# Graph attention on one core: factor loads behind the transposings, and the third Strassen unit one pass later

## The chip, the core and the metric

One NeuronCore of a Trainium2 chip runs the whole kernel. The metric is device microseconds of one execution, the median of the runs. The engines are TensorE (PE), VectorE (DVE), ScalarE (ACT), GpSimd (POOL) and SyncE (SP), which issues nearly all transfers (DMAs) here, in one queue, in the order of the code.

## The reference

x and the key and value inputs are 4096 x 512 in fp32, adj is 4096 x 4096.

```python
h = maximum(layernorm(x), 0)
q = h @ Wq.T + bq;  k = key @ Wk.T + bk;  v = value @ Wv.T + bv
scores = (q @ k.T) / 64 * adj
scores = where(abs(scores) < 1e-5, -1e9, scores)
out = x + (softmax(scores) @ v) @ Wm.T + bm
```

## The kernel before

Every number is split into a high and a low fp16 half, and a product is three fp16 matmuls (high by high, high by low, low by high; lines 873 to 875). Weights are folded, so that raw keys and values serve in place of k and v.

**Steps and passes.** The 4096 rows of x are 32 blocks of 128; the 4096 keys are 8 groups of 512. A *step* makes the scores of one block against one group (12 matmuls with 512 columns, or fewer, see below) and, for the tile of 11 steps ago, the values product (12 matmuls into R). 16 steps are a *pass*: two blocks against all groups. There are 16 passes, 0 to 15, and a tail. Every engine runs the same sequence of steps (`run`, line 520): passes 0 to FIRST - 1 written out, a loop up to pass 14, and pass 15 and the tail written out.

**Units.** From pass TWO_FROM on, two blocks by two key groups make a Strassen-Winograd *unit*: seven products of half size instead of eight, 42 matmuls instead of 48. A pass has two units from pass 3 on and three from THREE_FROM on. The right sides of the products are *factors* of the keys: B11, B21, B22 (raw quarters) and T1 to T4 (sums of quarters). They are made and stored in HBM (`key_factors`) in the first passes, 21 of them, 512 KB each, and read back into Kbuf in each pass. Four are *kept* in the core for two units (KEPT_TWO), four more for three (KEPT_THREE, in the place of key groups 2 and 3). The others go through three ring slots, 4, 5 and 6, each of which holds one factor and is loaded again when the product that reads it is done.

**Who needs which factor when.** In the first half of a pass: step 2 multiplies by (0, B11) from slot 4 and, after three of the four parts of its values product, by (0, B21) from slot 5; step 3 does so for unit 1 with (1, B11), slot 6, and (1, B21), slot 4; step 4 multiplies by T2 (kept), (0, T1), slot 5, and late in its values product by (0, B22), slot 6. With three units step 5 begins unit 2 with (2, B11) and ends with (2, B21); step 6 uses (1, T1) and (1, B22), step 7 (2, T1) and (2, B22). With two units step 5 is an ordinary step, and (1, B22) is needed in step 6. In the trace these are the groups `S<-Kbuf,qT` and `S<-Kbuf` of six matmuls, the second of a step after nine matmuls `R<-Vbuf,pT`; three more `R<-Vbuf,pT` end the step.

**The loads of SyncE.** *Start loads* (STARTS_TWO, STARTS_THREE) wait for the scores of the step before. *Inner loads* (INNER_TWO, INNER_THREE, lines 614 to 620; steps 2 to 4, or 2 to 6) wait for a unit product inside the step (`p1_mm`, `unit_mm`), since this frees the slot. Both are line 555. In a step of the first half they stand ahead of `load_probs` (line 591): the transposing of a tile of probabilities into pT (line 601, two slots), which waits for VectorE's low half (`p_lo`) and for the values product of the same step (`pv_done`). Then the adjacency tile of two steps later is loaded (line 539), when the step's scores have left PSUM (`z1_ready`). In steps 4 and 12 the finished output row is transposed into `ho` (`turn_out`, line 583): ahead of `load_probs` and the adjacency load. The output product of step 6 or 14 reads it, and ScalarE's copy into the same `row` buffer (line 1354, steps 5 and 14) waits until it has landed.

**Kept factors of three units.** They are loaded in steps 3 and 4 of the first pass with three units, two in each (line 678), and TensorE waits for them in step 7 (line 1075).

Of the kernel before, what the change touches and what calls it, by code (L numbers as in the profile page):

```python
# [25 lines left out]
def adjacency_attention(nc, x, adj, key, value, Wq, bq, Wk, bk, Wv, bv, Wm, bm, out):  # L26
# [34 lines left out]
    with ctx:  # L61
# [14 lines left out]
        ho = sb("ho", [P, 2, ND, P], fp16)  # L76
# [137 lines left out]

        FIRST_ORDER, SECOND_ORDER = [0, 1, 5, 7, 4, 3, 6, 2], [4, 2, 5, 3, 6, 0, 7, 1]
        FIRST_PROBS, SECOND_PROBS = [2, 3, 4, 5, 6, 7, 0, 1], [6, 7, 2, 3, 0, 1, 4, 5]
        UNIT, NU, MAKE_STEP, FIRST = 4, len(UNITS), 19, 5
        TWO_FROM, THREE_FROM = 3, 4
        RING_Q, MIX_Q = (4, 5, 6), 7
        KEPT_TWO = {(0, "T2"): 0, (0, "T3"): 1, (0, "T4"): 2, (1, "T2"): 3}  # L220
        KEPT_THREE = {(2, "T2"): -4, (2, "T3"): -3, (2, "T4"): -2, (1, "T3"): -1}
# [315 lines left out]
        def _(sp):  # L537
# [42 lines left out]
            INNER_TWO = {2: ((1, "B21"), 4), 3: ((0, "B22"), 6), 4: ((1, "B22"), 5)}  # L580
            INNER_THREE = {2: ((1, "B21"), 4), 3: ((0, "B22"), 6), 4: ((2, "B21"), 5), 5: ((1, "B22"), 4), 6: ((2, "B22"), 6)}

            def turn_out(s, rows):
                wait(sp, o_split, s.b - 1)
                sp.sem_inc(split_seen, 1)
                if s.has_next:
                    wait(sp, qp_done, s.b + 2)
                    sp.sem_inc(slot_seen, 1)
                sp.dma_start_transpose(ho[:, :, :, :].rearrange("p h s n -> p (h s) n"), rows).then_inc(o_in, 16)

            def load_probs(s):
                u = s.j - LAG_P
                wait(sp, p_lo, s.t - LAG_P + 1)
# [11 lines left out]
            def step(s):  # L605
                rows = row[:, :, :].rearrange("p h d -> p (h d)")
                if s.turned is not None and not (isinstance(s.t, int) and s.t < PASS):
                    h_T(s)
                starts = STARTS_THREE if s.three else STARTS_TWO
                if s.strassen and s.j in starts and (s.prefetch or s.j < 13):  # L610
                    sp.wait_ge(kt_stored, 16 * (2 * len(PIECES) if s.three else 32))
                    wait(sp, scores_done, s.t)
                    load_factor(*starts[s.j])
                inner = INNER_THREE if s.three else INNER_TWO
                if s.strassen and s.j in inner:
                    if s.j == 4 or s.j == 6:
                        wait(sp, unit_mm, 2 * s.before + s.j - 2)
                    else:
                        wait(sp, p1_mm, s.before + {2: 1, 3: 2, 5: 3}[s.j])
                    load_factor(*inner[s.j])  # L620
                if s.c == 4 and s.has_out and not last_out(s):
                    turn_out(s, rows)
                if s.early:
                    load_probs(s)
                if s.has_scores and s.more_adj:

                    wait(sp, z1_ready, s.t + 1)
                    sp.sem_inc(slot_seen, 1)
                    load_adj(s.b + (s.c + ADJ_SLOTS) // NC, group_at(s.i, s.j + ADJ_SLOTS), s.j % ADJ_SLOTS)
                if s.turned is not None and isinstance(s.t, int) and s.t < PASS:  # L630
                    h_T(s)
                if s.has_P and not s.early:
                    load_probs(s)
                if s.making is not None:
                    if s.making >= 0:
                        (w, t, part), half = PIECES[s.making // 2], s.making % 2
                        dst = kt[FACTORS.index((w, t)), :, :].rearrange("p (h s n) -> p h s n", h=2, s=2)
                        sp.wait_ge(kt_lo, s.making + 1)
                        sp.dma_start(dst[:, :, part, half * 256:(half + 1) * 256], tb[:, :, :]).then_inc(kt_stored, 16)
                if s.halves_q is not None:  # L640
                    wait(sp, q_split, s.halves_q - 1)
                    sp.sem_inc(split_seen, 1)
                    wait(sp, scores_done, NC * (s.halves_q - 2))
                    sp.sem_inc(slot_seen, 1)
                    sp.dma_start_transpose(qT[:, 1 - s.p, :, :, :].rearrange("p h s n -> p (h s) n"), rows).then_inc(q_in, 16)
                    if s.more_x:
                        sp.dma_start(xq[:, :], x[bass.ds(s.halves_q * P, P), :]).then_inc(x_in, 16)
                first_out = isinstance(s.t, int) and s.b == 2
                if s.c == first_out and s.has_out:
                    o = s.b - 2  # L650
                    if first_out:
                        in_pairs(sp, M // P - 2)
                    wait(sp, stored, 16 * o)
                    sp.dma_start(xr[:, :], x[bass.ds(o * P, P), :]).then_inc(x2_in, 16)
                if isinstance(s.t, int) and s.t < len(V_LOADS):
                    load_values(V_LOADS[s.t])
                if s.making is not None:
                    if s.making in range(1, 2 * 3 * NU, 2):
                        w, k = divmod(s.making // 2, 3)
                        factor, g, at = (("B11", UNITS[w][0], 0), ("B21", UNITS[w][0], 2), ("B22", UNITS[w][1], 2))[k]  # L660
                        raw = Kbuf[:, :].bitcast(fp16)[:, g * 2 * ND * CW:(g + 1) * 2 * ND * CW]\
                            .rearrange("p (h n) -> p h n", h=2)[:, :, at * CW:(at + 2) * CW]
                        sp.dma_start(kt[FACTORS.index((w, factor)), :, :].rearrange("p (h n) -> p h n", h=2), raw).then_inc(kb_stored, 16)
                if isinstance(s.t, int) and s.t in (43, 44, 45, 48):
                    k = (43, 44, 45, 48).index(s.t)
                    if k == 0:
                        sp.wait_ge(kb_stored, 16 * 3 * NU)
                        sp.wait_ge(x_step, chain_before(8))
                        sp.wait_ge(scores_done, 43)
                    sp.wait_ge(kt_stored, 16 * (28 if k == 3 else 16))  # L670
                    load_factor(list(KEPT_TWO)[k], k)
                if isinstance(s.t, int) and s.t in (49, 50):
                    if s.t == 49:
                        sp.wait_ge(x_step, chain_before(16))
                        sp.wait_ge(scores_done, 47)
                    for what, q in ([((0, "B11"), 4), ((0, "B21"), 5)], [((1, "B11"), 6)])[s.t - 49]:
                        load_factor(what, q)
                if isinstance(s.t, int) and s.i == THREE_FROM and s.j in (3, 4):
                    sp.wait_ge(kt_stored, 16 * 2 * len(PIECES))
                    sp.wait_ge(scores_done, s.t)  # L680
                    for what in list(KEPT_THREE)[2 * (s.j - 3):2 * (s.j - 2)]:
                        load_factor(what, KEPT_THREE[what])
                if s.c == 7 and s.has_out:
                    o = s.b - 2
                    if last_out(s):
                        for h in range(2):
                            sp.wait_ge(res_ready, o + 1 + h)
                            sp.dma_start(out[o * P:(o + 1) * P, h * 256:(h + 1) * 256], xr[:, h * 256:(h + 1) * 256]).then_inc(stored, 16)
                    else:
                        wait(sp, res_ready, o + 1)  # L690
                        sp.dma_start(out[bass.ds(o * P, P), :], xr[:, :]).then_inc(stored, 16)
# [178 lines left out]
        def _(pe):  # L870
# [184 lines left out]
            def step(s):  # L1055
                if s.has_scores:
# [11 lines left out]
                        last.then_inc(scores_done, 1)  # L1068
                    elif s.unit == 0:
                        wait(pe, z1_ready, s.t - 1)  # L1070
                        pe.wait_ge(kept_in, 16 * 4)
                        unit_product(S[s.j % 2], qT[:, 0, :, 0:2, :], landed_factor(s, "B11"), True).then_inc(p1_mm, 1)
                    elif s.unit == 1:
                        wait(pe, z1_ready, s.t - 1)
                        if s.w == 2:
                            pe.wait_ge(kept_in, 16 * 8)
                        wait(pe, s_ready, 2 * s.nth + 1)
                        unit_product(W[0], qS[:, :, 2:4, :], factor_at(s, "T2")[0], True).then_inc(unit_mm, 1)
                        unit_product(S[s.j % 2], qS[:, :, 0:2, :], landed_factor(s, "T1"), True).then_inc(unit_mm, 1)
                    elif s.unit == 2:  # L1080
                        wait(pe, z1_ready, s.t - 1)
                        unit_product(LATE[s.w], qS[:, :, 4:6, :], landed_factor(s, "T3"), True).then_inc(scores_done, 1)
                    else:
                        wait(pe, z1_ready, s.t - 1)
                        unit_product(LATE[s.w], qT[:, 1, :, 2:4, :], landed_factor(s, "T4"), False).then_inc(scores_done, 1)
# [793 lines left out]
```

## Time and profile before

| | us |
|---|---|
| median of 3 runs (1597.5 to 1598.77) | 1597.68 |
| the profiled execution | 1598.77 |
| its span, first to last instruction | 1596.6 |
| TensorE busy | 1527.8 |
| VectorE busy | 1137.9 |
| ScalarE busy | 650.9 |
| mean share of the 16 DMA engines | 76% |

The span is one execution as the profiler took it; the execution's own time is 2.2 us more. A matmul's duration in the profile (0.38 us) overlaps the next one, so the pace is read from the starts. "[0.75 <-DVE Zbuf L1696]" behind a row means that the engine idled 0.75 us before it, until that instruction of VectorE was done; "<-DMA Kbuf<-key_factors" means the landing of a factor. SPq rows are the issue of a transfer by SyncE, not its landing.

### The profile page before, as it was taken

Reading aid. Unit: us, or ns where it says so; the run is one execution under the profiler, and the core shown is the slowest. Engines: PE = TensorE matmul, PEld = TensorE weight load, DVE = VectorE, ACT = ScalarE, POOL = GpSimd, SP = SyncE. Lnnn points to the kernel's source line nnn. Section 1 sums busy time; section 2 is a strip of 40 time slices with the busy share of each in tenths; the row PEclk is TensorE's granted clock in tenths of the full one; section 3 lists DMA queues with packets and bytes.
Section 4 is the critical chain, followed back from the end, with each engine's and each line's share of the span. In section 5 each row is a group of like instructions: output and inputs, shape, how many; then the busy total and the mean of one; then the engine's idle time right before and its main releaser. Section 6 shows DMA issues by size and latency. Waiting matters only on the chain.

```text
span 1596.6 us, 24047 instructions
## 1 busy us (share of the span) xinstructions
PE 1527.8 (96%) x6992; PEld 690.4 (43%) x6992; DVE 1137.9 (71%) x2300; ACT 650.9 (41%) x1081; POOL 216.9 (14%) x291
## 2 busy tenths in 40 slices
PE   8898999977988999999999999999999999999998
PEld 5543444433433444444444444444444444444444
DVE  5989777755866768676776868676676867677673
ACT  5776434322442434334343433334343433434342
POOL 5163000010020010102001010201101010200100
PEclk9999999988999999999999999999999999999999
DMA  9834777766888897877778887778888787778854
GB/s 347 259 80 100 191 195 187 175 166 152 188 199 221 196 235 178 212 178 201 196 192 224 196 217 174 209 183 200 212 206 222 177 205 183 197 201 201 225 132 106
DMA packets 470445, 307.99 MB, mean 193 GB/s; under 512 B 378355, under 2 KB 390899, under 8 KB 470262
## 3 DMA queue, kind: packets, MB, share of 16 engines
q1 hardware_dynamic: 470384, 307.32, 76.2%
q8 instruction: 26, 0.43, 0.1%
q14 instruction: 29, 0.24, 0.0%
q10 hardware_dynamic: 6, 0.01, 0.0%
HBM read 196.35 MB, written 19.40 MB: 135 GB/s over the span
## 4 chain that ended last, share of the span: by engine, by line
PE 35%; issue 12%; DVE 6%; ACT 4%; DMA 2%; POOL 1%; SPq 1%; DVEq 0%; ACTq 0%; POOLq 0%
PE R L873 6%; PE R L875 6%; PE R L874 6%; PE S L873 4%; PE S L875 4%; PE S L874 4%; PE M L873 2%; PE M L874 2%; PE M L875 2%; DMA Kbuf<-key_factors 2%; DVE Zbuf L1661 1%; ACT drop L1339 1%; ACT Zbuf L1345 1%; DVE Zbuf L1717 1%; DVE Zbuf L1724 1%
## 5 line engine op out<-in xcount | busy, mean ns | idle before, releaser
L1339 ACT ACTIVATE drop<-Zbuf 128x512 f32<-128x512 f32 x256 | 160.8, 628 | 607.4 <-DVE cmx L1661 341.5
L873 PE MATMUL R<-Vbuf,pT 128*128 128x512 f16 x1008 | 383.8, 381 | 4.5 <-DMA pT<-ph 2.7
L874 PE MATMUL R<-Vbuf,pT 128*128 128x512 f16 x1008 | 383.5, 380 | 0.0
L875 PE MATMUL R<-Vbuf,pT 128*128 128x512 f16 x1008 | 383.3, 380 | 0.0
L873 PE MATMUL S<-Kbuf,qT 128*128 128x512 f16 x618 | 235.7, 381 | 26.8 <-DMA Kbuf<-key_factors 20.4
L875 PE MATMUL S<-Kbuf,qT 128*128 128x512 f16 x618 | 235.7, 381 | 0.0
L874 PE MATMUL S<-Kbuf,qT 128*128 128x512 f16 x618 | 235.6, 381 | 0.0
L1661 DVE CUSTOM_DVE_ANT_0 Zbuf<-drop,Zbuf 128x512 f32<-128x512 f32 x256 | 183.7, 718 | 0.0
L1769 DVE TENSOR_SCALAR drop<-drop,common 128x512 f32<-128x512 f32 x232 | 135.9, 586 | 64.7 <-ACT drop L1339 62.4
L1717 DVE SCALAR_TENSOR_TENSOR Zbuf<-S,rs,adjb 128x512 f32<-128x512 f32 x142 | 106.3, 748 | 72.1 <-PE S L875 59.8
L873 PEld LDWEIGHTS R<-Vbuf,pT 128*128 128x128 f16 x1008 | 99.0, 98 | 127.6 <-DMA pT<-ph 5.4
L875 PEld LDWEIGHTS R<-Vbuf,pT 128*128 128x128 f16 x1008 | 98.9, 98 | 120.0 <-issue 1.8
L874 PEld LDWEIGHTS R<-Vbuf,pT 128*128 128x128 f16 x1008 | 99.0, 98 | 119.2 <-issue 2.2
L1345 ACT ACTIVATE Zbuf<-Zbuf,smx,common 128x1024 f32<-128x1024 f32 x116 | 142.2, 1226 | 1.2 <-DVE smx L1680 1.2
L1651 DVE SCALAR_TENSOR_TENSOR osb<-Zbuf,osb 128x512 f16<-128x512 f32 x122 | 88.6, 726 | 40.7 <-ACT osb L1312 40.7
L865 POOL TENSOR_TENSOR xr<-xr,obias 128x512 f32<-128x512 f32 x32 | 42.7, 1333 | 532.6 <-DMA xr<-in_x_dram 532.6
L1651 DVE SCALAR_TENSOR_TENSOR ph<-Zbuf,ph 128x512 f16<-128x512 f32 x130 | 89.1, 686 | 36.2 <-ACT ph L1312 36.1
L873 PEld LDWEIGHTS S<-Kbuf,qT 128*128 128x128 f16 x618 | 60.6, 98 | 111.3 <-issue 37.8
L1724 DVE SCALAR_TENSOR_TENSOR Zbuf<-S,rs,Zbuf 128x512 f32<-128x512 f32 x88 | 66.0, 750 | 53.5 <-PE S L875 50.5
L873 PE MATMUL S<-Kbuf 128*128 128x512 f16 x202 | 77.1, 382 | 17.8 <-DVE Zbuf L1696 11.8
L875 PEld LDWEIGHTS S<-Kbuf,qT 128*128 128x128 f16 x618 | 60.7, 98 | 73.8 <-issue 1.4
L874 PEld LDWEIGHTS S<-Kbuf,qT 128*128 128x128 f16 x618 | 60.7, 98 | 69.8 <-issue 2.2
(277 smaller groups left out, 2053.4 us busy)
## 6 DMA issues: line engine op xcount, KB each, us to landing
Kbuf<-key_factors SPq DMA_DIRECT2D x174, 512.0 KB, 4.6
adjb<-in_adj_dram SPq DMA_DIRECT2D x256, 256.0 KB, 3.3
xq<-in_x_dram SPq DMA_DIRECT2D x32, 256.0 KB, 2.8
Kbuf<-in_L_gnn_key_dram SPq DMA_DIRECT2D x8, 1024.0 KB, 13.7
xr<-in_x_dram SPq DMA_DIRECT2D x32, 256.0 KB, 2.8
out_dram<-xr SPq DMA_DIRECT2D x31, 256.0 KB, 2.7
Vbuf<-in_L_gnn_value_dram SPq DMA_DIRECT2D x7, 1024.0 KB, 8.3
key_factors<-early SPq DMA_DIRECT2D x48, 128.0 KB, 2.5
```

The source lines that it names most:

```text
L865: nc.gpsimd.tensor_tensor(xr[:, :], xr[:, :], obias[:, :], ALU.add).then_inc(xr_ready, 1)
L873: nc.tensor.matmul(ps, lhs[0], rhs[0], start=start, stop=False, skip_group_check=added)
L874: nc.tensor.matmul(ps, lhs[0], rhs[1], start=False, stop=False, skip_group_check=added)
L875: return nc.tensor.matmul(ps, lhs[1], rhs[0], start=False, stop=stop, skip_group_check=added)
L1339: nc.scalar.activation(drop[:, :], tile_of(s.i, s.j), ACT.Abs).then_inc(abs_ready, 1)
L1345: nc.scalar.activation(at, at, ACT.Exp, bias=smx[:, pp, NC + 1:NC + 2], scale=unit_of(s.t, s.b - 1, pp, k), accum_out=psums[:, pp, k:k + 1 ...
L1651: nc.vector.scalar_tensor_tensor(out=rows_p(s)[:, 1, :], in0=probs_of(s.i, u), scalar=PSCALE, in1=rows_p(s)[:, 0, :], op0=ALU.mult, op1=AL ...
L1661: nc.vector.tensor_tensor_reduce(out=last, in0=drop[:, :], in1=last, scale=1.0, scalar=-3.4e38, op0=ALU.add, op1=ALU.max, accum_out=cmx[:, ...
L1717: nc.vector.scalar_tensor_tensor(out=z, in0=S[s.j % 2][:, :], scalar=shift, in1=adjb[:, s.j % ADJ_SLOTS, :], op0=ALU.add, op1=ALU.mult)\
L1724: nc.vector.scalar_tensor_tensor(out=z, in0=bank[:, :], scalar=shift, in1=other, op0=ALU.add, op1=ALU.add).then_inc(y_ready, 1)
L1769: nc.vector.tensor_scalar(drop[:, :], drop[:, :], *limits_of(s), ALU.is_lt, ALU.mult)\
```

## The change

THREE_FROM goes from 4 to 5, so that pass 4 runs with two units, and FIRST from 5 to 6, so that pass 5, the first with three, is still written out. The four kept factors of the third unit are loaded in steps 10 to 13 of the pass before, one in each, and TensorE waits for them once, at step 2 of a three-unit pass. In SyncE's steps 2 to 7 the inner load comes behind `load_probs` (and its table, for two or three units, is chosen there), and the transposing of the output row comes behind the adjacency load and, in step 12, behind `load_probs`.

```diff
-        UNIT, NU, MAKE_STEP, FIRST = 4, len(UNITS), 19, 5
-        TWO_FROM, THREE_FROM = 3, 4
+        UNIT, NU, MAKE_STEP, FIRST = 4, len(UNITS), 19, 6
+        TWO_FROM, THREE_FROM = 3, 5
...
-            def turn_out(s, rows):
-                wait(sp, o_split, s.b - 1)
-                sp.sem_inc(split_seen, 1)
-                if s.has_next:
-                    wait(sp, qp_done, s.b + 2)
-                    sp.sem_inc(slot_seen, 1)
-                sp.dma_start_transpose(ho[:, :, :, :].rearrange("p h s n -> p (h s) n"), rows).then_inc(o_in, 16)
-
...
                     load_factor(*starts[s.j])
-                inner = INNER_THREE if s.three else INNER_TWO
-                if s.strassen and s.j in inner:
-                    if s.j == 4 or s.j == 6:
-                        wait(sp, unit_mm, 2 * s.before + s.j - 2)
-                    else:
-                        wait(sp, p1_mm, s.before + {2: 1, 3: 2, 5: 3}[s.j])
-                    load_factor(*inner[s.j])
-                if s.c == 4 and s.has_out and not last_out(s):
-                    turn_out(s, rows)
                 if s.early:
                     load_probs(s)
+                    inner = INNER_THREE if s.three else INNER_TWO
+                    if s.j in inner:
+                        if s.j == 4 or s.j == 6:
+                            wait(sp, unit_mm, 2 * s.before + s.j - 2)
+                        else:
+                            wait(sp, p1_mm, s.before + {2: 1, 3: 2, 5: 3}[s.j])
+                        load_factor(*inner[s.j])
...
+                if s.c == 4 and s.has_out and not last_out(s):
+                    wait(sp, o_split, s.b - 1)
+                    sp.sem_inc(split_seen, 1)
+                    if s.has_next:
+                        wait(sp, qp_done, s.b + 2)
+                        sp.sem_inc(slot_seen, 1)
+                    sp.dma_start_transpose(ho[:, :, :, :].rearrange("p h s n -> p (h s) n"), rows).then_inc(o_in, 16)
                 if s.halves_q is not None:
...
-                if isinstance(s.t, int) and s.i == THREE_FROM and s.j in (3, 4):
+                if isinstance(s.t, int) and s.i == THREE_FROM - 1 and 10 <= s.j < 14:
                     sp.wait_ge(kt_stored, 16 * 2 * len(PIECES))
+                    sp.wait_ge(kb_stored, 16 * 3 * NU)
                     sp.wait_ge(scores_done, s.t)
-                    for what in list(KEPT_THREE)[2 * (s.j - 3):2 * (s.j - 2)]:
-                        load_factor(what, KEPT_THREE[what])
+                    what = list(KEPT_THREE)[s.j - 10]
+                    load_factor(what, KEPT_THREE[what])
...
                         wait(pe, z1_ready, s.t - 1)
-                        pe.wait_ge(kept_in, 16 * 4)
+                        pe.wait_ge(kept_in, 16 * (8 if s.three else 4))
                         unit_product(S[s.j % 2], qT[:, 0, :, 0:2, :], landed_factor(s, "B11"), True).then_inc(p1_mm, 1)
                     elif s.unit == 1:
                         wait(pe, z1_ready, s.t - 1)
-                        if s.w == 2:
-                            pe.wait_ge(kept_in, 16 * 8)
```

SyncE's queue in the loop, steps 2 and 3, before. `pT` rows are the transposings of probabilities, `Kbuf` rows factor loads, `adjb` rows adjacency loads; brackets hold the semaphores that a row waits for:

```order
L555 DMA Kbuf<-key_factors 128x2048 [waits p1_mm]
L378 REGISTER_ALU
L601 DMA_TRANSPOSE pT<-osb 128x8x128 [waits p_lo,pv_done]
L378 REGISTER_ALU
L539 ISA [waits z1_ready]
L539 DMA adjb<-in_adj_dram 128x512
L555 DMA Kbuf<-key_factors 128x2048 [waits scores_done,kt_stored]
L378 REGISTER_ALU
L555 DMA Kbuf<-key_factors 128x2048 [waits p1_mm]
L378 REGISTER_ALU
L601 DMA_TRANSPOSE pT<-ph 128x8x128 [waits p_lo,pv_done]
```

The same two steps of SyncE now:

```order
L593 DMA_TRANSPOSE pT<-osb 128x8x128 [waits p_lo,pv_done]
L378 ISA
L555 DMA Kbuf<-key_factors 128x2048 [waits p1_mm]
L378 REGISTER_ALU
L539 ISA [waits z1_ready]
L539 DMA adjb<-in_adj_dram 128x512
L555 DMA Kbuf<-key_factors 128x2048 [waits scores_done,kt_stored]
L378 REGISTER_ALU
L593 DMA_TRANSPOSE pT<-ph 128x8x128 [waits p_lo,pv_done]
L378 REGISTER_ALU
L555 DMA Kbuf<-key_factors 128x2048 [waits p1_mm]
```

Each load that waits for `p1_mm` has changed places with the transposing of its step; the start load (`scores_done`) stays ahead of it.

SyncE's queue in the written-out pass 4, from step 4's start on, before: two kept loads behind step 3's adjacency load, the start and the inner load of step 4, and the output row.

```order
L539 DMA adjb<-in_adj_dram 128x512 [waits z1_ready]
L555 DMA Kbuf<-key_factors 128x2048 [waits scores_done,kt_stored]
L555 DMA Kbuf<-key_factors 128x2048
L555 DMA Kbuf<-key_factors 128x2048 [waits scores_done,kt_stored]
L555 DMA Kbuf<-key_factors 128x2048 [waits unit_mm]
L589 DMA_TRANSPOSE ho<-row 128x8x128 [waits o_split,qp_done]
L601 DMA_TRANSPOSE pT<-osb 128x8x128 [waits p_lo,pv_done]
```

The same place of pass 4 now:

```order
L539 DMA adjb<-in_adj_dram 128x512 [waits z1_ready]
L555 DMA Kbuf<-key_factors 128x2048 [waits scores_done,kt_stored]
L593 DMA_TRANSPOSE pT<-osb 128x8x128 [waits p_lo,pv_done]
L555 DMA Kbuf<-key_factors 128x2048 [waits unit_mm]
L539 DMA adjb<-in_adj_dram 128x512 [waits z1_ready]
L636 DMA_TRANSPOSE ho<-row 128x8x128 [waits o_split,qp_done]
L555 DMA Kbuf<-key_factors 128x2048 [waits scores_done,kt_stored]
```

The kept loads are gone from here, the inner load stands behind the transposing, and the output row behind the adjacency load, with step 5's start load behind it.

## Rows read from the trace of the kernel before

**Rows 1.** The page, busy us of the engines

```profile
PE 1527.8 (96%) x6992; PEld 690.4 (43%) x6992; DVE 1137.9 (71%) x2300; ACT 650.9 (41%) x1081; POOL 216.9 (14%) x291
```

**Rows 2.** Pass 4, then a steady pass: length, busy by engine, clock, DMA

```profile
462.70:561.60 98.90, 91.88 (x415) 40.49 (x414) 67.06 (x135) 36.20 (x61) 10.31 (x14) 0.98 0.86 212
930.16:1022.03 91.87, 90.07 (x416) 40.12 (x415) 66.08 (x132) 35.30 (x59) 10.30 (x14) 1.00 0.78 200
```

**Rows 3.** Waits, TensorE's scores and SyncE's queue: total, times, longest us

```profile
PE S L873 <- DMA Kbuf<-key_factors: 26.1, 14, 9.0
...
SPq L600 <- PE R L875: 139.3, 106, 3.7
```

**Rows 4.** Timeline of TensorE, steps 2 to 6 of a steady pass: start, duration

```profile
935.12 0.38 PE L875 MATMUL R<-Vbuf,pT 128*128 128x512 f16 x1
...
938.86 0.39 PE L873 MATMUL S<-Kbuf,qT 128*128 128x512 f16 x1
...
940.59 0.38 PE L875 MATMUL R<-Vbuf,pT 128*128 128x512 f16 x1
...
946.25 0.38 PE L873 MATMUL S<-Kbuf 128*128 128x512 f16 x1 [0.75 <-DVE Zbuf L1696]
...
947.98 0.38 PE L875 MATMUL R<-Vbuf,pT 128*128 128x512 f16 x1
...
952.01 0.39 PE L873 MATMUL S<-Kbuf,qT 128*128 128x512 f16 x1 [0.41 <-ACT Zbuf L1299]
...
953.74 0.38 PE L875 MATMUL R<-Vbuf,pT 128*128 128x512 f16 x1
...
959.21 0.39 PE L873 MATMUL S<-Kbuf 128*128 128x512 f16 x1 [0.52 <-DVE Zbuf L1696]
```

**Rows 5.** Timeline of SyncE's queue beside it: issue, its length

```profile
932.50 0.66 SPq L555 DMA_DIRECT2D Kbuf<-key_factors  x1
...
935.61 1.24 SPq L601 DMA_TRANSPOSE pT<-osb  x1
937.18 0.34 SPq L539 DMA_DIRECT2D adjb<-in_adj_dram  x1
937.64 0.85 SPq L555 DMA_DIRECT2D Kbuf<-key_factors  x2
941.07 1.24 SPq L601 DMA_TRANSPOSE pT<-ph  x1
...
943.10 0.86 SPq L555 DMA_DIRECT2D Kbuf<-key_factors  x2
944.79 1.24 SPq L589 DMA_TRANSPOSE ho<-row  x1
948.45 1.23 SPq L601 DMA_TRANSPOSE pT<-osb  x1
...
954.23 1.23 SPq L601 DMA_TRANSPOSE pT<-ph  x1
```

**Rows 6.** Loads of L555: five behind a transposing (990 to 1025), then 113 (750 to 1560)

```profile
DMA to landing us min/median/max: 3.6/4.0/4.4
...
DMA to landing us min/median/max: 3.5/4.6/6.6
```

**Rows 7.** Timeline of TensorE, long waits of passes 3 and 4

```profile
366.37 0.58 PE L873 MATMUL S<-Kbuf,qT 128*128 128x512 f16 x1 [7.41 <-DMA Kbuf<-key_factors]
...
449.73 0.39 PE L873 MATMUL M<-A_sb,ho 128*128 128x512 f16 x1 [2.72 <-DMA ho<-row]
...
486.06 0.38 PE L873 MATMUL S<-Kbuf,qT 128*128 128x512 f16 x1 [3.29 <-DMA Kbuf<-key_factors]
...
486.60 0.63 PE L875 MATMUL S<-Kbuf,qT 128*128 128x512 f16 x1
...
489.90 0.38 PE L874 MATMUL R<-Vbuf,pT 128*128 128x512 f16 x1
```

**Rows 8.** Timeline of ScalarE, step 5 of the steady pass

```profile
956.17 0.72 ACT L1354 ACTIVATE row<-xq,small 128x512 f16<-128x512 f32 x1 [1.09 <-DVE xq L1396]
```

## The prediction

> **What bounds the kernel now.** I read the page's busy shares first: TensorE is busy 1527.8 of 1596.6 us [rows 1], so the end is set by TensorE's work plus whatever keeps it waiting. A table by stretches then gives the rhythm [rows 2]. A three-unit pass of the steady part takes 91.87 us with 414 matmuls (174 for scores, 192 for values, 48 in the two projections; the rows also count a few of the neighbours); the first pass with three units (pass 4) takes 98.9 us. Matmuls follow each other at 0.216 us: eight steps between 946.25 and 947.98 [rows 4]. So 414 of them are 89.4 us, and a steady pass idles only 2.4 us. There is almost no cover on TensorE: any new wait adds to the time nearly in full. The waits say who can make it wait [rows 3]: the largest cause in scores is the landing of a key factor (26.1 us, 14 times), and SyncE's queue itself stands 139.3 us, 106 times, at L600, where a transposing of probabilities waits for the values product of its own step. That is the row that decides this case, because the change puts a factor load behind that place.
>
> The timeline of TensorE in one steady pass [rows 4] and of SyncE's queue beside it [rows 5] show the distances. I call x the start of the last matmul of a step's values product. For steps 2, 3, 4 and 5, x is 935.12, 940.59, 947.98 and 953.74, and the probabilities' transposings are issued at 935.61, 941.07, 948.45 and 954.23: always x + 0.48. They wait for that product and nothing else. The inner loads are not so tied: that of step 2 goes at 932.50, 3.1 us ahead of its step's transposing, those of steps 3 and 4 as the second of the two in the rows of 937.64 and 943.10.
>
> **The change part by part.**
>
> *Inner loads behind the transposing (steps 2 to 6 of each pass from 3 on).* Each load can now be issued only after x + 0.48 and after the transposing's own issue. The adjacency load, which stands in that place now, follows it by 1.57 us (935.61 to 937.18) [rows 5]; I take 1.5, so x + 1.98. How long it then takes to land: five loads that each stand right behind a transposing in steps 12 to 15 and step 2 took 3.6 to 4.4 us, median 4.0; over all loads of the steady part it is 3.5 to 6.6, median 4.6 [rows 6]. I take 4.1 (nearest to the five, which have the same predecessor), and 0.08 until the product starts: x + 6.16. When the product is due in the kernel before, present waits included, stands in rows 4:
> - step 2's load is needed in step 3's second product, 938.86 = x + 3.74: late by 2.42 us;
> - step 3's, in step 4, 946.25 = x + 5.66: late by 0.50;
> - step 4's (third unit), in step 5, 952.01 = x + 4.03: late by 2.13;
> - step 5's, in step 6, 959.21 = x + 5.47: late by 0.69;
> - step 6's is needed only in step 7, behind the output product (12 matmuls), two ring products (12) and most of a values product (9): 34 steps of 0.216, x + 7.3, not late.
>
> Sum 5.7 us for a pass. With 3.6 to landing it is 1.92 + 0 + 1.63 + 0.19 = 3.7; with 4.9 (between the five's 4.4 and the 6.6 of crowded loads) it is 3.2 + 1.3 + 2.9 + 1.5 = 8.9. The lateness of one step doesn't hide that of the next, since the next transposing waits for the next values product, which has moved along. VectorE and ScalarE follow the scores and move too, so their waits of 0.75, 0.41 and 0.52 us in rows 4 stay; they are in the due times. Three-unit passes are now 5 to 15, eleven of them: 11 x 5.7 = **+62.7 us** (40 to 98).
>
> *Start loads.* They stand where they stood, 0.45 us later, since the inner load is issued ahead of the adjacency load. The load of (2, B11) in step 4 goes out 2.5 us after x of step 3 (943.10) and is needed one matmul after 947.98, at x + 7.6; issued up to 0.5 us later and with the median of 4.6 us to landing [rows 6] it is down at x + 7.6, and step 4 ends 0.5 us later than now. I book 0.
>
> *Output row's transposing (step 4 and 12) behind the adjacency load.* In step 4 it moves from 944.79 = x - 3.2 [rows 5] to x + 2.8; even with 5 us to landing it is down at x + 7.8. Its readers are ScalarE's copy into the same row buffer in step 5, at 956.17 = x + 8.2 [rows 8], which moves 2.1 us later with TensorE, and the output product at the end of step 6. Cost 0. Queued behind it is now step 5's start load (1, T1), 1.3 us later; it would be 1.3 us late for step 6's first ring product, but step 5's own 2.1 us of lateness covers it. If that cover is gone, 1.3 us come back. In step 12 it no longer delays a transposing that waits for the values product anyway: 0.
>
> *Three units from pass 5 instead of 4.* A unit saves 6 of 48 matmuls, so pass 4 gains 6: 420 x 0.216 = 90.7 us. It keeps some 2.0 us of the usual waits and gets two of the late loads (2.42 + 0.50; with two units the load of step 4 is only needed in step 6): 95.6 us. Now it takes 98.9 [rows 2], with four kept loads crowded between the others and a wait of 3.29 us for a load queued behind them [rows 7]. So **-3.3 us** (0 to -6). The four loads move to steps 10 to 13 of pass 4, one for each step behind waits that hold already; steps 8 to 15 have no late factor in the trace: 0.
>
> *Pass 3.* It waits 7.41 us for (1, B11) [rows 7]; this load now has one more 512 KB load right ahead of it (step 2's inner load, which went out before that step's values product). I take +1.5, the middle between nothing and the 3.1 us over which landings range [rows 6]. Step 3's load is late here too, +0.9. **+2.4 us** (0 to 5).
>
> *One more unrolled pass.* The same instructions, and the 91.87 us of a looped pass are what its matmuls and the waits of rows 4 make, so nothing is left to win or lose at the loop's ends: 0 (-0.5 to +1).
>
> Sum: 62.7 - 3.3 + 2.4 = +61.8. The profiled span of 1596.6 becomes 1658.4; the execution took 1598.77, 2.2 more than its span, which gives 1660.6. The median of the runs is 1.1 below the profiled execution: 1659.5, say **1660 us**.
>
> **The rivals.**
> - *The clock falls as well.* After the wait of 2.72 us the matmul at 449.73 took 0.39 us, full clock (2.4 GHz); after the 3.29 us at 486.06 the granted clock was at its lower level of 1.2 GHz (0.63 us for the matmul of 486.60), and ten steps to 489.90 took 3.84 us instead of 2.16: 1.7 us lost [rows 7]. The two long waits that I forecast idle 2.55 us each, just under the 2.72; with 4.6 us to landing they idle 3.05 us, between the two cases. If both cost a fall in eleven passes, 22 x 1.7 = 37 us more: 1697. Against it: 2.55 is on the safe side, and only the largest landing times cross. [...] The row of 2.72 us speaks against it, that of 3.29 us for it.
> - *Only the two widest delays show.* If loads land in 3.6 us, VectorE's own waits cover steps 3 and 5, and the middle loop costs 1.9 + 1.6 a pass: 11 x 3.5 = 39, 1636.
> - *Faster: the queue is relieved.* If the transposings were what the loads held up, they would now land earlier, pass 4 would give its 3.3 us, and the factor waits of the later passes (26.1 less 9.0 and 7.4 in pass 3 and 3.3 in pass 4 = 6.4 us) would go: 1588. It decides from the point at which a load lands within 1.7 us of its issue; no load in rows 6 took under 3.5, and the transposings hold to x + 0.48 with or without a load ahead.
> - *The later third unit gives nothing back:* pass 4 keeps its 98.9 us for another reason (in its first steps the last factors are still being made) and adds 1.3 us for 6 matmuls: 1664.
>
> **How the numbers follow.** The forecast with its last rival 0.72 (own range 1638 to 1688); the falling clock 0.16; only two delays 0.06; faster 0.04; no change within 0.2% (about what this measurement can tell from none) 0.02, if the queue of transfers hides the order altogether. Range 1636 to 1698: the low end is the two-delay case and the bound 11 x 3.7, the high end the falling clock. Faster 0.04, same 0.02, slower 0.94.
>
> **What would show it.** In the timeline of a steady pass every inner load stands 1.4 to 1.6 us behind its transposing; TensorE's second products of steps 3, 4, 5 and 6 name the landing of a key factor as their releaser, with idle times near 2.6, 1.2, 2.6 and 1.2 us; a steady pass takes 97.6 us with 414 matmuls; pass 4 takes 95 to 96 with 420 and no wait for kept factors; the factor waits of TensorE grow from 26 us to some 105 (eleven times 7.6, and some 20 in passes 3 and 4). If the inner loads land 2 us after issue, or are issued ahead of the end of the values product, the forecast is wrong; if matmuls of 0.63 us stand behind the long waits, the first rival is right.

## The result

| | before | changed |
|---|---|---|
| median of the runs, us | 1598.01 (1597.5 to 1598.77, 4 runs) | 1654.72 (1650.92 to 1658.66, 4 runs) |
| profiled execution, its span, us | 1598.77, 1596.6 | 1648.3, 1646.5 |

The ratio is 1.0355, interval 1.0321 to 1.0389: slower by 56.7 us, where 62 were forecast (1660). Of the changed kernel's page, the busy time of each engine, and the shares of the chain that ended last:

```profile
PE 1534.5 (93%) x6998; PEld 692.3 (42%) x6998; DVE 1135.8 (69%) x2295; ACT 649.8 (39%) x1080; POOL 217.1 (13%) x291
...
PE 71%; DMA 14%; DVE 6%; SPq 5%; issue 3%; ACT 2%; DVEq 0%; ACTq 0%
```

Of its view of the waits, the rows of TensorE for key factors and of SyncE for the values product (sum in us, count, longest):

```profile
PE S L871 <- DMA Kbuf<-key_factors: 83.3, 50, 8.6
...
SPq L592 <- PE R L873: 197.8, 109, 4.8
```

There are six matmuls more than in [rows 1], and TensorE is busy 7 us longer in a span that is 50 us longer. Its waits for key factors went from 26.1 us in 14 places [rows 3] to 83.3 us in 50. SyncE's standing at the transposing (now line 592) grew from 139.3 to 197.8 us.

Where the 49.9 us of the two spans lie, from the starts of step 2's first product in both timelines:

| stretch | before | changed | difference |
|---|---|---|---|
| up to pass 3's first product | 350.69 | 347.80 | -2.9 |
| pass 3 | 112.0 | 112.9 | +0.9 |
| pass 4 | 98.9 | 95.4 | -3.5 |
| passes 5 to 15 | 1011.6 | 1066.9 | +55.3 |
| to the end | 23.4 | 23.4 | 0 |

The first row is hardly an effect of the edits. Ahead of pass 3 they move only the output rows' transposings, the first of them at 171 us, and 2.4 of the 2.9 us are there at 67 us. The kernels below that differ from the kernel before in one edit have this start between 347.5 and 350.2 us. By stretches (length, busy by engine, clock, DMA), pass 4 and a steady pass, which answer to [rows 2]:

```profile
460.70:556.15 95.45, 91.34 (x421) 40.71 (x420) 64.43 (x130) 35.82 (x60) 10.37 (x14) 1.00 0.79 203
942.41:1037.79 95.38, 90.15 (x415) 39.97 (x414) 66.19 (x132) 35.31 (x59) 10.44 (x14) 1.00 0.74 192
```

The timeline of TensorE in that pass, against [rows 4] (start, duration):

```profile
947.37 0.38 PE L873 MATMUL R<-Vbuf,pT 128*128 128x512 f16 x1
...
952.87 0.39 PE L871 MATMUL S<-Kbuf,qT 128*128 128x512 f16 x1 [1.88 <-DMA Kbuf<-key_factors]
...
954.61 0.38 PE L873 MATMUL R<-Vbuf,pT 128*128 128x512 f16 x1
...
960.50 0.38 PE L871 MATMUL S<-Kbuf 128*128 128x512 f16 x1 [0.98 <-DMA Kbuf<-key_factors]
...
962.22 0.38 PE L873 MATMUL R<-Vbuf,pT 128*128 128x512 f16 x1
...
967.76 0.39 PE L871 MATMUL S<-Kbuf,qT 128*128 128x512 f16 x1 [1.88 <-DMA Kbuf<-key_factors]
...
969.50 0.38 PE L873 MATMUL R<-Vbuf,pT 128*128 128x512 f16 x1
...
971.67 0.39 PE L871 MATMUL S<-Kbuf 128*128 128x512 f16 x1 [0.50 <-DMA Kbuf<-key_factors]
...
974.98 0.39 PE L871 MATMUL S<-Kbuf 128*128 128x512 f16 x1
```

And of SyncE's queue, against [rows 5] (start, length of the issue):

```profile
947.86 1.25 SPq L593 DMA_TRANSPOSE pT<-osb  x1
949.26 0.47 SPq L555 DMA_DIRECT2D Kbuf<-key_factors  x1
...
955.08 1.24 SPq L593 DMA_TRANSPOSE pT<-ph  x1
956.44 0.51 SPq L555 DMA_DIRECT2D Kbuf<-key_factors  x1
...
962.70 1.24 SPq L593 DMA_TRANSPOSE pT<-osb  x1
964.09 0.47 SPq L555 DMA_DIRECT2D Kbuf<-key_factors  x1
...
965.50 1.24 SPq L636 DMA_TRANSPOSE ho<-row  x1
966.85 0.76 SPq L555 DMA_DIRECT2D Kbuf<-key_factors  x1
969.98 1.24 SPq L593 DMA_TRANSPOSE pT<-ph  x1
971.33 0.54 SPq L555 DMA_DIRECT2D Kbuf<-key_factors  x1
```

As in the prediction, x is the start of the last matmul of a step's values product. The transposing of step 2 stands at x + 0.49 (947.37 to 947.86), the inner load 1.40 us behind it, and the product that needs it starts at x + 5.50 where it was due at x + 3.74: 1.76 us late. The product that needs step 3's load starts at x + 5.89 instead of 5.66, that of step 4's load at x + 5.54 instead of 4.03, and that of step 5's load (974.98) at x + 5.48 instead of 5.47. The wait of 0.50 at 971.67 is another load's: the start load of 966.85, behind the output row's transposing. These four differences make the 3.5 us by which this pass is longer than that of [rows 2]. It is one of the shortest of its kind: passes 5 to 15 take 97.0 us on the mean.

### The profile page after: what moved, and what is told of

Same layout as the page of the kernel before. It is cut to its first block, busy times and chain, and to the rows that moved or that the text cites. A ratio compares the mean times of both kernels' runs of the same rounds, so it can differ in the third digit from the quotient of the medians.

```text
span 1646.5 us, 23808 instructions
## 1 busy us (share of the span) xinstructions
PE 1534.5 (93%) x6998; PEld 692.3 (42%) x6998; DVE 1135.8 (69%) x2295; ACT 649.8 (39%) x1080; POOL 217.1 (13%) x291
## 4 chain that ended last, share of the span: by engine, by line
PE 71%; DMA 14%; DVE 6%; SPq 5%; issue 3%; ACT 2%; DVEq 0%; ACTq 0%
PE R L871 11%; PE R L872 11%; PE R L873 11%; DMA Kbuf<-key_factors 11%; PE S L871 9%; PE S L873 8%; PE S L872 8%; SPq L593 4%; PE M L871 3%; PE M L872 3%; PE M L873 3%; DMA ho<-row 1%; PE R L989 1%; DVE Zbuf L1657 1%; DMA key_factors<-early 1%
## 5 line engine op out<-in xcount | busy, mean ns | idle before, releaser
L871 PE MATMUL S<-Kbuf,qT 128*128 128x512 f16 x628 | 239.9, 382 | 66.4 <-DMA Kbuf<-key_factors 66.0
L873 PE MATMUL S<-Kbuf,qT 128*128 128x512 f16 x628 | 240.2, 382 | 0.0
L872 PE MATMUL S<-Kbuf,qT 128*128 128x512 f16 x628 | 239.9, 382 | 0.0
L873 PEld LDWEIGHTS R<-Vbuf,pT 128*128 128x128 f16 x1008 | 98.9, 98 | 120.5 <-issue 2.5
L872 PEld LDWEIGHTS R<-Vbuf,pT 128*128 128x128 f16 x1008 | 98.9, 98 | 119.2 <-issue 2.0
```

The lines of the kernel that those rows point to most:

```text
L871: nc.tensor.matmul(ps, lhs[0], rhs[0], start=start, stop=False, skip_group_check=added)
L872: nc.tensor.matmul(ps, lhs[0], rhs[1], start=False, stop=False, skip_group_check=added)
L873: return nc.tensor.matmul(ps, lhs[1], rhs[0], start=False, stop=stop, skip_group_check=added)
```

## The experiments

All ratios are to the kernel before, run beside it on the same chip; its median there is 1595.76, 1594.45 or 1596.44 us.

**The parts of the change alone.** The inner loads only:

> The kernel before, with only the inner loads put behind their step's transposing of probabilities; pass 4 keeps three units and its kept loads, the output row keeps its place. My theory: this edit alone makes the whole slowdown, so about +50 to +60 us over before (1648 to 1660): a steady pass near 95.2 us (91.87 plus the lateness of the loads of steps 2 and 4, 1.8 and 1.5 us as in the changed kernel's trace, plus up to 0.3 of steps 3 and 5), 12 passes, and a few falls of the clock. The start load of step 6's first ring product should not be late here, since the output row is not ahead of it. The rival that the two other edits carry a good part of it: under +40 us.

```diff
-                inner = INNER_THREE if s.three else INNER_TWO
-                if s.strassen and s.j in inner:
-                    ... load_factor(*inner[s.j])
                 if s.c == 4 and s.has_out and not last_out(s):
                     turn_out(s, rows)
                 if s.early:
                     load_probs(s)
+                    inner = ...
+                    if s.j in inner: ... load_factor(*inner[s.j])
```

Measured 1653.49 against 1595.76, ratio 1.0362 (1.0333 to 1.0390), within the 1648 to 1660 expected. This edit alone is as slow as the whole change; the two others cancel within 3 us. Which loads are late is not quite the same: here the start load for step 5's first product, (2, B11), makes TensorE wait too, 0.2 to 1.1 us in eight passes, where the changed kernel has such a wait in two, of 0.2 us.

The third unit a pass later, with SyncE's order of before (one kept load is issued a step):

> The kernel before, with only the third unit from pass 5, one more written-out pass and the four kept loads in steps 10 to 13 of pass 4; SyncE's order in steps 2 to 6 is that of before. My theory: pass 4 goes from 98.9 to about 93 us with 420 matmuls, since the waits of 1.09, 3.29 and 0.74 us for loads behind the kept ones and the fall of the clock go, and 1.3 us of matmuls come; -4 to -6 us in all, 1592 to 1594. Rival: the written-out code or pass 5 gives it back, 1597 to 1599.

```diff
-        UNIT, NU, MAKE_STEP, FIRST = 4, len(UNITS), 19, 5
-        TWO_FROM, THREE_FROM = 3, 4
+        UNIT, NU, MAKE_STEP, FIRST = 4, len(UNITS), 19, 6
+        TWO_FROM, THREE_FROM = 3, 5
...
+                if ... s.i == THREE_FROM - 1 and 10 <= s.j < 14:
```

Measured 1592.82, ratio 0.9984 (0.9972 to 0.9997), 2.9 us faster where 4 to 6 were expected; the time lies in the 1592 to 1594 named only because the kernel before ran at 1595.76 beside it. Pass 4 in its table of stretches takes 95.0 us where 93 were expected, 3.9 less than in [rows 2], with 1.3 us more matmuls:

```profile
461.30:556.30 95.00, 91.43 (x422) 40.70 (x420) 64.49 (x130) 35.82 (x60) 10.21 (x14) 1.00 0.81 205
```

The output row's transposing only:

> The kernel before, with only the output row's transposing behind the adjacency load. My theory: the start load of (1, T1) goes out 1.3 us later; before it lands at 955.24 for a product at 955.28, so nothing covers it here and step 6 starts its first ring product about 1.3 us late in every three-unit pass: 12 x 1.3 = +15 us, 1613; as the ring product starts VectorE's mix, its wait of 0.5 us moves along. Rival: the later load makes room for others and VectorE's wait of 0.52 us hides part of it: +0 to +8.

```diff
-                if s.c == 4 and s.has_out and not last_out(s):
-                    turn_out(s, rows)
                 if s.early:
                     load_probs(s)
...
+                if s.c == 4 and s.has_out and not last_out(s):
+                    turn_out(s, rows)
                 if s.halves_q is not None:
```

Measured 1600.64 against 1595.76, ratio 1.0035 (1.0024 to 1.0046), +4.9 us: my 15 was wrong, the rival's 0 to 8 right. SyncE's timeline and then TensorE's show why:

```profile
948.27 1.24 SPq L589 DMA_TRANSPOSE ho<-row  x1
949.61 1.01 SPq L555 DMA_DIRECT2D Kbuf<-key_factors  x2
```

```profile
953.93 0.39 PE L873 MATMUL S<-Kbuf 128*128 128x512 f16 x1 [0.87 <-DMA Kbuf<-key_factors]
```

The start load is 1.3 us late at its issue and the first ring product of step 6 waits 0.87 us for it, but no second wait follows in step 6, where 0.52 us for VectorE stood before [rows 4]. The later the ring product starts, the less is left of VectorE's wait behind it. Here the new wait ahead of an old one is paid only by the difference, 0.4 us.

**Which loads.** Steps 2 and 4 put back, then each of the two alone in the kernel before:

> The changed kernel with the inner loads of steps 2 and 4 put back ahead of the transposing; those of steps 3, 5 and 6 and the output row stay behind. My theory: the two waits of about 2 us in each pass go (2 x 1.6 x 11 = 36 us and the falls of the clock behind them), step 3's 0.2 to 0.5 stays, and the start load behind the output row is now uncovered and costs 1.3 us a pass instead of 0.5: 1654.7 - 44 + 9 = about 1618 (1608 to 1626). If the output row's place is free, 1602 to 1608. If lateness just moves from one load to the next, over 1635.

```diff
+                if s.early and s.j in inner and s.j in (2, 4): ... load_factor(*inner[s.j])
                 if s.early:
                     load_probs(s)
-                    if s.j in inner:
+                    if s.j in inner and s.j not in (2, 4):
```

Measured 1609.46, ratio 1.0091 (1.0063 to 1.0119): 13.7 over before, at the low end of the 1608 to 1626 expected. Putting back two of the five inner loads takes 43 of the 57 us away.

> The kernel before with a single edit: step 2's inner load behind its transposing. Theory: step 3's second product waits 1.8 to 2.0 us in each of 12 three-unit passes and 1 us or nothing in pass 3: +20 to +24 us, plus 1.6 us for each fall of the clock, say 0 to 5 of them: 1616 to 1627. Rival, that the waits of a pass only add up because the loads crowd each other: one alone would cost under 1 us a pass, 1598 to 1608.

```diff
-                if s.strassen and s.j in inner:
+                if s.strassen and s.j in inner and s.j not in (2,):
...
                     load_probs(s)
+                    if s.j in inner and s.j in (2,): ... load_factor(*inner[s.j])
```

Measured 1625.42 against 1594.45, ratio 1.0176 (1.0144 to 1.0208): +31, more than the 20 to 24 of the wait itself, at the top of what falls of the clock were to add. In the trace the twelve waits for this load sum to 25.5 us (1.86 to 2.49 each), and six falls of the clock make some 10; some of this is swallowed by waits for VectorE that stood there before.

> The kernel before with a single edit: step 4's inner load behind its transposing. Step 2's alone cost +31 where I had 20 to 24, with falls of the clock in 6 of 12 passes and start loads crowded 0.2 to 0.3 us late behind it. If single loads cost more than their share because the crowd behind them is new each time, this one costs 12 x 1.5 plus some 5 to 10: +22 to +30. If only its own lateness counts: +14 to +20.

The edit is the same with (4,). Measured 1617.80 against 1596.44, ratio 1.0148 (1.0122 to 1.0174): +21.4, just under the range I gave and just over the other. In eleven of its passes the wait at this place sums to 21.3 us, of which 11 x 0.41 stood there before for ScalarE, so some 17 us are new, and three falls of the clock make some 5. In pass 4 the load was late in the kernel before as well (3.29 us, now 3.42). So step 4's own lateness is what was forecast for it alone (14 to 20), and the clock makes the rest.

What step 2's load adds besides its own lateness stands in TensorE's timeline of that kernel; the first two rows are the waits of one pass, the others show the clock in another:

```profile
950.70 0.39 PE L879 MATMUL S<-Kbuf,qT 128*128 128x512 f16 x1 [1.86 <-DMA Kbuf<-key_factors]
954.35 0.39 PE L879 MATMUL S<-Kbuf 128*128 128x512 f16 x1 [0.24 <-DMA Kbuf<-key_factors]
...
1231.79 0.39 PE L879 MATMUL S<-Kbuf,qT 128*128 128x512 f16 x1 [1.98 <-DMA Kbuf<-key_factors]
...
1232.96 0.63 PE L881 MATMUL S<-Kbuf,qT 128*128 128x512 f16 x1
```

The late inner load also puts the start load of step 3 closer behind it, which is then 0.24 us late; in four other passes it is (2, B11) for step 5's first product that is late, by 0.2 to 0.8 us. And after a wait of only 1.98 us the granted clock went to 1.2 GHz (0.63 us for a matmul) for nine or ten matmuls, which costs 1.7 us. This happened behind the wait for this load in 6 of the 12 three-unit passes. The waits after which it fell were 1.95, 1.96, 1.98, 2.22, 2.40 and 2.49 us; others of 1.97, 2.06, 2.32 and 2.46 us left the clock alone.

**How far behind.** One place further back, behind the adjacency's loads instead of right behind load_probs:

> The changed kernel with the inner loads put one place further back, behind the adjacency load as well (issue 0.45 us later or more where that load waits for the scores' tile). If the lateness of each load is what the time is made of, each of the late loads comes 0.5 to 0.9 us later still: 2 to 2.5 us a pass, 11 passes: +22 to +28 over the changed kernel, and waits near 2.5 us instead of 2.0, which should throw the clock back more often than 5 times: 1676 to 1690 in all. If the loads' place hardly matters once they are behind the transposing: 1655 to 1662.

```diff
-                    ... load_factor(*inner[s.j])
                 if s.has_scores and s.more_adj:
                     ... load_adj(...)
+                if s.early and s.j in inner: ... load_factor(*inner[s.j])
```

Measured 1752.46, ratio 1.0998 (1.0957 to 1.1040): +158, not the +82 to +96 expected. The direction held, the size was off by almost two. The timelines of step 4, TensorE's and then SyncE's, show where the rest comes from:

```profile
1010.52 0.38 PE L873 MATMUL R<-Vbuf,pT 128*128 128x512 f16 x1
...
1017.84 0.39 PE L871 MATMUL S<-Kbuf,qT 128*128 128x512 f16 x1 [3.71 <-DMA Kbuf<-key_factors]
```

```profile
1012.56 0.35 SPq L539 DMA_DIRECT2D adjb<-in_adj_dram  x1
1013.07 0.33 SPq L555 DMA_DIRECT2D Kbuf<-key_factors  x1
```

The load is issued at x + 2.55 instead of 1.87, 0.68 us later as expected, but lands 4.7 us after its issue instead of 3.6, with 256 KB of adjacency right ahead of it. The product starts at x + 7.32 instead of 5.54: 1.8 us for a place in the queue. In the eleven passes the load of this step lands 4.4 to 5.3 us after its issue, where the changed kernel has 3.5 to 4.4. The pass shown takes 101.9 us and is the shortest; the others take about 103 to 107. The clock fell more than twenty times in passes 3 to 15, some 35 us beyond the falls that the kernel before has.

**What holds the loads.** Between the two waits of the transposing:

> The changed kernel with one line of places different: the inner load stands behind the transposing's wait for VectorE's low half, and ahead of its wait for the values product (so ahead of the transposing too). Theory: what makes the inner loads late is the wait for the values product of their own step, with the 1.4 us of the transposing's issue; VectorE's low half is ready 1.4 to 1.5 us before that product ends, and the load behind it lands just in time. So nearly all goes: the two waits of 2 us are under 0.5, and 1597 to 1612 is left (third unit later -3, output row +5, a margin of 0 to 1 us a pass). Rival: being behind VectorE's half is already too late for step 2 and 4, and half of the loss stays: 1620 to 1635.

```diff
             def load_probs(s):
                 wait(sp, p_lo, s.t - LAG_P + 1)
                 sp.sem_inc(split_seen, 1)
+                if s.early and s.j in inner: ... load_factor(*inner[s.j])
                 turn = s.t - LAG_P
                 ... wait(sp, pv_done, ...)
```

Measured 1601.54 against 1596.44, ratio 1.0031 (1.0013 to 1.0049). Of the 57 us only 5 are left, as expected. Its timelines of SyncE and TensorE, step 2's load and its product, then the wait that is left:

```profile
930.00 0.34 SPq L555 DMA_DIRECT2D Kbuf<-key_factors  x1
931.28 1.24 SPq L601 DMA_TRANSPOSE pT<-osb  x1
```

```profile
930.79 0.38 PE L874 MATMUL R<-Vbuf,pT 128*128 128x512 f16 x1
...
934.53 0.39 PE L872 MATMUL S<-Kbuf,qT 128*128 128x512 f16 x1
...
952.12 0.39 PE L872 MATMUL S<-Kbuf 128*128 128x512 f16 x1 [1.03 <-DMA Kbuf<-key_factors]
```

The load is issued ahead of x, and the product starts at x + 3.74, as in the kernel before. All else is as in the changed kernel, so it is the wait for the values product of the same step, with the transposing's issue, that makes the loads late; VectorE's half is early enough. The two were not parted by a run; in the changed kernel's timeline 0.49 of the 1.89 us between x and the load are the wait and 1.40 the issue. What is left is mostly the start load behind the output row (the wait of 1.03 us at 952.12), which alone cost 4.9.

**Faster than both.** The waits that remain in a steady pass are 0.75 and 0.52 us for VectorE and 0.41 for ScalarE [rows 4]. I moved what stands ahead of that work, on top of the later third unit:

> A try for a faster kernel: that with the third unit from pass 5 and SyncE's old order, in which VectorE makes the low halves of the output row (step 3) and of the normalised row (step 5) only behind the mixed sums of steps 4 and 6. In the kernel before TensorE waits 0.75 and 0.52 us for these sums, which stand behind the two row operations of 0.75 us each. If TensorE's second ring product then starts as soon as its factor is there, up to 1.5 us a pass goes: 1592.8 - 15 = 1578. Rival: the factor loads of steps 3 and 5 are down only then (they landed within 0.1 us of their need), and the waits just change their name: 1588 to 1593.

```diff
                     ... (unit 1: the two mixed sums)
+                    before = Step(s.i, s.j - 1)
+                    if s.j == 4 and before.has_out and not last_out(before):
+                        out_low(before)       # low half of the output row
+                    if s.j == 6 and before.halves_h is not None:
+                        row_low(before)       # low half of the normalised row
... (the same two operations are left out in steps 3 and 5 of a pass with units)
```

1578.21 against 1594.45, ratio 0.9889 (0.9864 to 0.9915). The time is the expected one to 0.2 us, in part by luck: the kernel before ran 1.3 us faster here, so the gain over the third unit alone is 13 us, not 15.

> As the one with rows behind the mixes, and besides the start loads of steps 3 to 6 go ahead of the adjacency load of the step before, 0.45 us sooner, in passes with three units. If the first ring products' loads were the next limit, this gives back 0.3 to 0.5 us a pass: 3 to 6 us below it. Rival: the adjacency tile, 0.5 us later, or ScalarE's copy is the limit: the same within 2 us.

```diff
+                if s.three and s.early and s.j + 1 in starts and s.j < 6:
+                    wait(sp, scores_done, s.t + 1)
+                    load_factor(*starts[s.j + 1])
                 if s.has_scores and s.more_adj:
```

(The start load of these steps is left out at its old place.) 1569.21, ratio 0.9827 (0.9799 to 0.9855): 9 us below the last, more than the 3 to 6 expected.

> The fastest so far (start loads first, rows behind the mixes), and ScalarE runs the exponent of steps 2 and 4 behind the copy of the next step's unit product instead of ahead of it. Its passes still wait 0.86 us for that copy, which stands behind 1.2 us of exponent. If the copy is then ready in time and the probabilities made from the exponent are not needed sooner: 11 passes x 0.6 to 0.86 = -6 to -9 us, 1561 to 1563. Rival: the rows of probabilities come 0.6 us later and VectorE's chain takes the wait over: 1568 to 1572.

```diff
                     nc.scalar.activation(SUM_U[s.w], ..., ACT.Copy).then_inc(p1_ready, 1)
+                    if s.j in (3, 5) and exp_after_copy(Step(s.i, s.j - 1)):
+                        exponent(Step(s.i, s.j - 1))
...
-                if s.c % 2 == 0 and s.has_exp:
+                if s.c % 2 == 0 and s.has_exp and not exp_after_copy(s):
```

1561.99 against 1596.44, ratio 0.9797 (0.9776 to 0.9818): 34.5 us below the kernel before, where the last one was 25.2 below it. Steady passes of the last two kernels, by stretches, the first with ScalarE's exponent still ahead of the copy:

```profile
912.83:1003.05 90.22, 89.69 (x415) 40.37 (x414) 65.98 (x132) 35.32 (x59) 10.41 (x14) 1.00 0.79 203
```

```profile
908.83:998.34 89.51, 89.51 (x416) 40.41 (x415) 65.96 (x132) 35.53 (x59) 10.40 (x14) 1.00 0.81 205
```

TensorE is busy in all of the 89.5 us. Such a pass is at the pace of its 414 matmuls (89.4 us by 0.216 each).

## Why the prediction held, and where it was off

- *Which place decides:* right. In the pass shown each inner load stands 1.35 to 1.40 us behind its transposing, that stands at x + 0.48, and the kernel with the load ahead of this one wait loses 5 us instead of 57.
- *Lateness of the inner loads, 5.7 us a pass, 62.7 in all:* right in kind, too large. Passes 5 to 15 took 55.3 us more, 5.0 each, and that includes the clock; without its falls it is 4.3 each. Issue came at x + 1.83 to 1.89, not 1.98, and the loads of steps 2 to 5 landed after 3.9 us on the mean of the eleven passes (3.5 to 5.0), not 4.1. These 0.1 and 0.2 us are saved on each of four loads, which is most of the 1.4 us that the sum has too much. In the pass shown landing took 3.6 to 3.9 us, and the low end of my sum (1.92 + 0 + 1.63 + 0.19) was near the 1.76 + 0.23 + 1.51 + 0.01 measured. So both terms of the distance were a little too long, and neither by much.
- *Step 5's load, 0.69 us, and the start load behind the output row, 0:* missed in the pass shown. The start load keeps step 6's first ring product waiting 0.50 us (971.67), so its cover didn't suffice; step 5's inner load is then just in time. But the 0.50 us stand in the place of VectorE's 0.52 [rows 4], and the second product of step 6 starts at x + 5.48 where x + 5.47 was due. Both together cost next to nothing here, not 0.69.
- *The clock:* I had this as a rival with 0.16, since a wait of 2.72 us had left the clock at its upper level [rows 7]. In the changed kernel's profiled execution it fell in five steady passes, behind waits of 2.10, 2.31, 2.44, 2.71 and 3.09 us, 1.7 us each, some 8 us of the 55. The waits I had called the safe side, under 2.72 us, were not safe. It also fits the spread. The executions with a mean granted clock of 0.987 have spans of 1649.1 and 1649.3 us, those with 0.982 have 1656.5 and 1656.8. What TensorE loses at half clock is 1 minus that mean, times the span: 21 us and 30 us, a difference of 8 to 9, near the 7.4 of the spans. So 1.7 us times a number of falls that changes from run to run belongs in the sum. The Trainium skill (TensorE: Matmul & The Clock Gate, section HAM oscillation) describes a kernel in which a wait of some 3 to 5 us for a transfer, behind each short burst of matmuls, throttles the array again every time. The trace agrees with it in part: here too the falls follow waits for a transfer, but shorter ones, and most waits of 1.95 to 3.09 us in passes 5 to 15 passed without a fall.
- *Pass 4, -3.3 us:* measured -3.5. In the kernel with this edit alone, which has no late inner loads, it is -3.9, and the run as a whole gained 2.9.
- *Pass 3, +2.4 us:* measured +0.9. The wait for (1, B11) grew from 7.41 to 8.10 us only, that for VectorE fell from 3.65 to 1.90, and that for the transposing into `ho` [rows 7] grew from 2.72 to 4.09, with a fall of the clock behind it that the kernel before doesn't have there.
- *Output row 0 in the sum:* alone it costs 4.9 us; I had written 1.3 us a pass if the cover is gone, and it is 0.4, since the wait is only 0.87 and 0.52 of it takes the place of VectorE's.
- *The total, 62 forecast and 57 measured, is near by luck:* one term was overstated and another left out. By the sum above the kernel before, with a mean granted clock of 0.993, loses 11 us at half clock, the changed one 21 or 30. With no more falls than before, its times of 1651 and 1658.5 us would both be near 1640, an estimate: 42 us for the lateness of the loads with the two small terms, where 62 were forecast.

The faster rival falls: in the changed kernel the waits of TensorE for factors grew, and the transposings stand at the same distance behind the values product with and without a load ahead. The rival of two delays only, 3.5 us a pass, did better: it is just what the pass shown has (3.51 us), and the mean without the falls of the clock, 4.3, lies between it and the 5.7 of the forecast, nearer to the rival. Its 1636 misses only because the clock came on top. The rival of the clock had 22 falls; five came in the profiled execution. The rival in which the later third unit gives nothing back falls with the 3.5 us of pass 4.

## What to carry to other kernels

In a queue of transfers that is issued in order, put ahead of a waiting entry whatever is ready before it and needed soon: here one place in the order, ahead of one wait instead of behind it, is worth 50 us. Price a moved load by three numbers: when the entry ahead of it is released, what bytes stand ahead of it, and when its reader is due; then look at which other waits of the reader the delay swallows. On an engine that is busy 96% of the time, read each remaining short wait of a steady pass, and look at what stands ahead of the releasing instruction on its own engine; three such changes of order gave 31 us.

## What the runs showed of the hardware

- The granted clock fell behind single waits of 1.95 to 3.09 us in some passes and stayed up behind waits of 1.97 to 2.46 us in others, and a wait of 2.72 us in the kernel before left it up. Such a fall cost 1.7 us.
- A 512 KB load landed 3.9 us after its issue on the mean (3.5 to 5.0) right behind a transposing, and 4.8 us (4.4 to 5.3) behind a 256 KB load that was issued 0.5 us ahead of it; in the pass shown the place was worth 1.8 us where the issue moved by 0.7.
- The late loads' costs about add up. Steps 2 and 4 alone cost +31 and +21 us; steps 3, 5 and 6 come to some 12 (the 13.7 with 2 and 4 put back, less 4.9 for the output row, plus 2.9 for the third unit). The sum, 64, can't be told from the 57.7 of all five together, given the intervals. Step 2's load costs 10 us more than step 4's: its own waits are 25.5 us against 17, and its clock fell six times against three (5 us); whether the number of falls is due to its place or to chance was not tried.
